# Layer 0 attention: pair sums halved on GpSimd, the join on VectorE left out, eight half rows per four heads summed on TensorE, five probability buffers

## The chip, the cores and the metric

The program runs on the 8 cores of one Trainium2 chip, each core with its own share of the work and no exchange between them. The metric is the device time of the slowest core in microseconds, the median of several executions. A core has a matrix engine (TensorE, PE in the rows; its weight loads are PEld), VectorE (DVE), ScalarE (ACT), GpSimd (POOL) and SyncE (SP), which issues most of the DMA transfers. Each engine runs its own instructions strictly in program order and waits on semaphores.

## The reference

Two cross-attention layers in float32. Layer 0 lets 512 latents attend to 1601 context tokens and themselves (16 heads of 32), followed by an output projection, an RMS norm and an MLP. Layer 1 has 32 query heads over the 1601 tokens and ends in a layer norm. Only layer 0's attention is touched by the change:

```python
h = jnp.concatenate([x, latents], axis=1)                      # 1601 + 512 = 2113 tokens
q = (latents @ q_w + q_b).reshape(b, k_len, NH, DH)
kv = (h @ kv_w + kv_b).reshape(b, p + k_len, NH, DH, 2)
attn = jnp.einsum('bkhd,bnhd->bhkn', q, kmat) / DH
attn = jnp.where(full_mask[:, None, None, :], attn, -jnp.inf)
attn = jax.nn.softmax(attn.astype(jnp.float32), axis=-1)
attn_out = jnp.einsum('bkhn,bnhd->bkhd', attn, v)
```

## The kernel before

A core owns one batch row and 256 of its 512 latents (L = 256). Layer 0 first projects values and keys (to about 130 us of the profile), then walks through 16 heads (about 130 to 283 us), then comes the MLP (`middle`), then layer 1. The heads are the part that matters here. For one head:

- A, 10 of them: score products only to find the row maxima, 424 columns each, into a ring of three PSUM banks (`psR`). VectorE reduces each (T, line 833); N, M, Ma turn the maxima into two rows of the head's query stack.
- B, steps 0 to 4: the transposed scores, four tiles of 128 tokens in one step, and in step 4 only the last 65 tokens (`128*65` in the rows). P: ScalarE's exponentials of one step (line 769) into one of `NPT0` = 4 buffers of 1024 columns.
- W: probabilities times values on TensorE, one step at a time. E copies the head's output.
- The softmax denominators: C, GpSimd adds the two buffers of a pair of steps (line 668, two per head); D, VectorE adds the two pair sums (the join, line 853); F, GpSimd adds the two halves of that 1024-wide sum (line 679); L, GpSimd adds the last 65 tokens (line 685). Per four heads Y sums the rows of the four totals on TensorE with a matrix of ones (line 981, 8 matmuls), R takes reciprocals, X collects the four outputs, Xd multiplies.

Q projects the queries of the next four heads (ScalarE part Qa, VectorE part Qd), J the keys of layer 1. Both use the `psR` ring too, in order, as do M, Y and X.

Keys and queries of a head lie in one of `SLOTS` = 4 stacks. SyncE refills a stack for head h with seven transfers (`stack`, line 619): it waits until the last B step of head h-4 is done and until Qd of the group is done, then issues three copies of queries, three of keys (`later_keys`, from DRAM) and one of the last query rows. The first A of head h waits for all seven to land; Qa of the next group waits until the stacks of the whole group have landed:

```python
sp.wait_ge(s_b, bb[("B", h - SLOTS, STEPS0 - 1)])
pe.wait_ge(s_stack[s], 112 * (h // SLOTS + 1))   # A, qt == c == 0
act.wait_ge(s_stack[s], 112 * g)                 # Qa
```

The order of all this is fixed when the program is built: `plan_heads0` simulates the engines with lengths (`LENGTH0`, hundredths of a microsecond), due times (`due0`, from `PERIOD0`, `LEAD0`, `AFTER0`) and the time `TRANSFER` = 480 after which it takes a stack to be in, and each engine's program is its part of that list. On the chip only the order is left.

Of the kernel before, what the change touches and what calls it, by code (L numbers as in the profile page):

```python
# [86 lines left out]
NPT0, NPT1 = 4, 7  # L87
# [6 lines left out]
PER_HEAD = 2  # L94
NCH = 4
TOTALS = ((0, 3), (1, 3), (0, 0), (1, 0)), ((0, 1), (1, 3), (0, 2), (1, 2))
WK1_ROW = 1

# [36 lines left out]
def order(plan, *kinds):  # L135

    out, n = {}, 0
    for item in plan:
        if item[0] in kinds:
# [5 lines left out]
ENGINES0 = {"PE": ("A", "M", "B", "W", "Y", "X", "J", "Q"), "DVE": ("T", "N", "D", "R", "Xd", "Jd", "Qd"),  # L145
            "ACT": ("P", "Ma", "E", "Ya", "Ja", "Qa"), "POOL": ("C", "F", "L")}
LENGTH0 = {"A": 20, "T": 52, "N": 56, "M": 24, "Ma": 38, "B": 51, "P": 93, "C": 238, "D": 113, "F": 121, "L": 73, "W": 44,
           "E": 30, "Y": 88, "Ya": 30, "R": 86, "X": 92, "Xd": 34, "J": 296, "Ja": 48, "Jd": 55, "Q": 180, "Qa": 38, "Qd": 40}
# [3 lines left out]
PERIOD0, FIRST0, LEAD0, SPREAD0, MAXIMA0 = 827, -89, 1701, 1.263, 686  # L152
AFTER0 = {"W": 541, "P": 1478, "last": -1054, "C": 645, "D": 1921, "F": 2154, "L": 257, "E": -1915, "Y": 876, "X": 916, "R": 1657, "Q": 210}
J_FIRST, J_PERIOD = 102155, 2806


def due0(k, x):

    if k in ("N", "Ma", "Ya", "Xd", "Ja", "Jd", "Qa", "Qd"):
# [11 lines left out]
    if k in "DFLE":  # L171
        return end + AFTER0[k]
    if k == "J":
        return J_FIRST + x[0] * J_PERIOD
    if k == "Q":
        return FIRST0 + 4 * (x[0] - 1) * PERIOD0 + AFTER0[k]
    return FIRST0 + 4 * (x[0] + 1) * PERIOD0 + AFTER0[k]


def plan_heads0():  # L180
# [6 lines left out]
            "C": [(h, i) for h in heads for i in range(PER_HEAD)], **{k: [(h,) for h in heads] for k in ("D", "F", "L", "E")},  # L187
            **{k: [(g,) for g in groups] for k in ("Y", "Ya", "X", "Xd")}, "R": [(g, i) for g in groups for i in range(QT)],
            **{k: [(c,) for c in range(4)] for k in ("J", "Ja", "Jd")}, **{k: [(g,) for g in groups[1:]] for k in ("Q", "Qa", "Qd")}}
# [7 lines left out]
    def stack_in(h):  # L197

        return h < 4 or (done("B", h - 4, FULL0, later=TRANSFER) and done("Qd", h // 4) and (h % 4 or done("Qd", h // 4, later=TRANSFER)))

    def ready(k, x):
# [15 lines left out]
        if k == "P":  # L217
            if not done("B", *x):
                return False
            if x[1] == FULL0:  # L220
                return n < NLAST0 or (done("X", (n - NLAST0) // 4) and done("L", n - NLAST0))
            f = FULL0 * n + x[1] - NPT0
            return f < 0 or (done("W", *divmod(f, FULL0)) and done("C", *divmod(f // 2, PER_HEAD)))
        if k == "C":
            return done("P", n, 2 * x[1] + 1) and (n < 2 or done("F", n - 2))
        if k == "D":
            return done("C", n, 1)
        if k == "F":
            return done("D", n) and (n < 4 or done("Y", n // 4 - 1)) and (n < 12 or done("Q", 3)) and (n != 2 or done("Q", 1))
        if k == "L":  # L230
            return done("F", n) and done("P", n, FULL0)
# [4 lines left out]
        if k == "Y":  # L236
            return done("L", 4 * n + 3)
# [243 lines left out]
def layer0_attention(nc, ctx, ios, keep, sem):  # L481
# [32 lines left out]
    own = sb("chains", [P, 2, 1024])  # L514
# [3 lines left out]
    chains = [own[:, 0, :], own[:, 1, :]]  # L518
    chains += [wv[:, 2 * i:2 * i + 2, :].rearrange("p a n -> p (a n)") for i in range(2)]
# [22 lines left out]
    s_pairs, s_quad, s_fold, s_total, s_sum = (sem("l0_" + n) for n in ("pairs_added", "all_added", "folded", "totals", "sums"))  # L542
# [14 lines left out]
    exps = order(plan, "P")  # L557
    x_mid, (wk1, wv1) = keep["tile_a"], narrow_weights(keep["tile_b"])
# [29 lines left out]
    def totals(h):  # L588

        tile, row = TOTALS[h >= H0 - 4][h % 4]  # L590
        return (wq, wk)[tile][:, row, :]
# [4 lines left out]
    def _(sp):  # L596
# [41 lines left out]
        sp.dma_start(wv1[:, :, :], ios["wv1"]).then_inc(s_wv1_mid, 16)  # L638
        sp.wait_ge(s_quad, H0)
        sp.dma_start(wv[:, 0:2, :], ios["wo0"][:, 0:2, :]).then_inc(s_wo_mid[0], 16)  # L640
        sp.wait_ge(s_fold, H0)
        sp.dma_start(wv[:, 2:4, :], ios["wo0"][:, 2:4, :]).then_inc(s_wo_mid[1], 16)
        sp.wait_ge(s_m, m_uses[("Y", H0 // 4 - 1)])
        sp.dma_start(x_mid[:, 0:QT, :], ios["x"]).then_inc(s_x_mid, 16)

    @block.gpsimd
    def _(pool):
        for s in range(SLOTS):
            pool.memset(kst[0:96, s, N0:N0 + 1].bitcast(F32), 0.0).then_inc(s_pad, 1)
        pool.memset(mz[:, :, :, 0:96].bitcast(F32), 0.0).then_inc(s_zero, 1)  # L650
        for item in plan:

            if item[0] == "U":
                u, n = item[1], unit(item[1])
                pool.wait_ge(s_thi, u + 1)
                pool.tensor_tensor(tok[:, u % 2, 1, :, 0:n], hT[:, :, u * TOK:u * TOK + n], tok[:, u % 2, 0, :, 0:n].bitcast(F32),  # L656
                                   ALU.subtract).then_inc(s_tlo, 1)

            elif item[0] == "C":
                _, h, i = item  # L660
                full = FULL0 * h + 2 * i + 1
# [24 lines left out]

    @block.scalar
    def _(act):
# [13 lines left out]
        for item in plan:  # L702
# [58 lines left out]
            elif item[0] == "P":  # L761
# [3 lines left out]
                if p < FULL0:  # L765
                    if full >= NPT0:
                        act.wait_ge(s_pv, full - NPT0 + 1)
                        act.wait_ge(s_pairs, (full - NPT0) // 2 + 1)
                    act.activation(pt[:, full % NPT0, :], score_banks(n), ACT.Exp, scale=1.0 / D0).then_inc(s_exp, 1)  # L769
                else:  # L770
                    r = rows(T0 - 1, N0)
                    if h >= NLAST0:
                        act.wait_ge(s_m, m_uses[("X", (h - NLAST0) // 4)])
                        act.wait_ge(s_total, h - NLAST0 + 1)
# [10 lines left out]
    def _(dve):  # L785
        dve.memset(ones[:, :], 1.0).then_inc(s_ones, 1)
        for item in plan:
# [61 lines left out]
            elif item[0] == "D":  # L849
                h = item[1]  # L850
                pair, quad = (chains[(PER_HEAD * h + i) % NCH] for i in range(PER_HEAD))
                dve.wait_ge(s_pairs, PER_HEAD * (h + 1))
                dve.tensor_tensor(quad, quad, pair, ALU.add).then_inc(s_quad, 1)
# [13 lines left out]
    def _(pe):  # L867
        for item in plan:
# [108 lines left out]
            elif k == "Y":  # L977
                pe.wait_ge(s_total, 4 * (item[1] + 1))
                for half in range(2):
                    for j in range(4):  # L980
                        mm = pe.matmul(psM[32 * j:32 * j + 32, 0:L], ones[:, :], totals(4 * item[1] + j)[:, half * L:half * L + L],
                                       start=half == 0, stop=half == 1, skip_group_check=True)
# [17 lines left out]
def middle(nc, ctx, ios, keep, sem):  # L1000
# [45 lines left out]
    for_act = [("T", q) for q in range(QT)] + [("H", f) for f in range(NF)] \  # L1046
# [4 lines left out]
    kq = {x: i + 1 for i, x in enumerate([x for x in for_act if x[0] == "Q"])}  # L1051
# [4 lines left out]
    def _(sp):  # L1056
# [17 lines left out]
        sp.wait_ge(s_ones, 1)  # L1074
        copy_keys(sp, kst, k1, 0, s_k1)
# [5 lines left out]
    def _(pool):  # L1081
# [9 lines left out]
        for item in for_act:  # L1091
            if item[0] != "Q":
                continue
            n = kq[item]
            if n == 1:
# [8 lines left out]
    def _(act):  # L1104
        for item in for_act:
# [5 lines left out]
            if k == "Q":  # L1111
# [101 lines left out]
    def _(pe):  # L1213
# [31 lines left out]

        for t in range(EARLY_V - 1):
# [647 lines left out]
```

## Time and profile before

| | us |
|---|---|
| median of 3 runs | 575.9 (572.99 to 576.85) |
| the profiled execution | 575.33 |
| its span, slowest core (core 3) | 573.5 |
| spans of all cores | 567.9 to 573.5 |
| between span and time | 1.8 |

In a timeline row the first two numbers are start and duration in us from the start of the span, then engine, source line, operation, output<-inputs, shape and count; a bracket gives the idle time just before and what ended it. Consecutive instructions of one kind are merged into one row.

### The profile page before, as it was taken

The numbers are of one execution on the slowest core, as the hardware profiler recorded it, in microseconds if no ns is written. First come the engines' busy times: TensorE is split into PE (matmuls) and PEld (weight loads), VectorE is DVE, ScalarE is ACT, GpSimd is POOL, SyncE is SP. The second block draws the span as 40 slices with busy tenths as digits, with TensorE's granted clock in tenths as the row PEclk, the third lists the DMA queues.
The fourth block names the chain that finished last, engine by engine and source line by source line (L and its number), as shares of the span: only waits on it lengthen the run. The fifth ranks groups of instructions, "written<-read, shape, count | busy, mean of one in ns | idle before, by whom it ended". The sixth has DMA issues, their size and how long they took to land. (4 is left out here: it accounts for less than half of the span.)

```text
span 573.5 us, 9783 instructions; the slowest of 8 cores (567.9 to 573.5 us)
## 1 busy us (share of the span) xinstructions
PE 521.0 (91%) x3440; PEld 343.7 (60%) x3440; DVE 413.8 (72%) x1026; ACT 301.0 (52%) x409; POOL 269.5 (47%) x155
## 2 busy tenths in 40 slices
PE   3799999979999989999789998989999999999993
PEld 1588788867665656655368986655545454445331
DVE  0654225535997999994479973887998998988755
ACT  1422221114655645766122223048999999899970
POOL 0311112003785876889304004219679677686511
PEclk9799999997998998999999999969999999999998
DMA  8932169520553534520497744760440431300001
GB/s 204 284 132 73 41 171 196 133 65 12 134 126 75 126 84 115 132 81 1 133 300 223 192 168 61 163 131 3 58 50 9 59 40 21 43 2 1 2 0 38
DMA packets 28158, 55.64 MB, mean 97 GB/s; under 512 B 5597, under 2 KB 17694, under 8 KB 26190
## 3 DMA queue, kind: packets, MB, share of 16 engines
q1 hardware_dynamic: 20190, 47.75, 35.6%
q10 hardware_dynamic: 7920, 7.26, 4.3%
q8 instruction: 28, 0.46, 0.3%
q14 instruction: 20, 0.16, 0.1%
HBM read 36.11 MB, written 7.02 MB: 75 GB/s over the span
## 5 line engine op out<-in xcount | busy, mean ns | idle before, releaser
L1579 DVE CUSTOM_DVE_ANT_0 tile_b<-l_psR,maskN 128x400 f32<-128x400 f32 (+1 forms) x256 | 132.9, 570 | 21.2 <-PE l_psR L1678 20.3
L1494 POOL TENSOR_TENSOR l_pt<-l_pt,l_maskT 128x1024 f32<-128x1024 f32 x50 | 118.0, 2396 | 54.6 <-ACT l_pt L1534 54.6
L833 DVE TENSOR_REDUCE l_acc<-l_psR 128x1 f32<-128x424 f32 (+1 forms) x160 | 85.9, 584 | 9.1 <-PE l_psR L933 8.8
L769 ACT ACTIVATE l_pt<-l_psB 128x1024 f32<-128x1024 f32 x64 | 64.5, 1025 | 39.4 <-PE l_psB L958 38.6
L1678 PE MATMUL l_psR<-split_w,qst 64*128 64x400 f32 (+1 forms) x256 | 75.2, 423 | 5.4 <-DVE l_acc L1579 2.6
L1549 ACT ACTIVATE l_pt<-l_pt 128x1024 f32<-128x1024 f32 (+1 forms) x73 | 75.6, 1065 | 1.2 <-DVE l_pt L1605 0.5
L1678 PEld LDWEIGHTS l_psR<-split_w,qst 64*128 64x128 f32 x256 | 38.7, 190 | 59.4 <-DVE l_acc L1579 49.4
L933 PE MATMUL l_psR<-l_kst,l_qst 128*128 128x424 f32 (+1 forms) x160 | 57.7, 407 | 9.9 <-DVE l_acc L833 4.6
L1731 PE MATMUL l_psO<-l_pt,V 128*32 128x512 f32 (+1 forms) x416 | 59.6, 613 | 0.0
L656 POOL TENSOR_TENSOR l_tok<-hT,l_tok 128x1024 fp32r<-128x1024 f32 (+1 forms) x9 | 18.2, 2025 | 87.7 <-ACT l_tok L745 87.7
L921 PE MATMUL l_psB<-l_wvs,l_tok 128*128 128x512 f32 (+1 forms) x204 | 52.7, 413 | 4.5 <-DVE l_wvs L792 4.5
L730 ACT ACTIVATE tile_c<-l_psR,consts 128x256 fp32r<-128x256 f32 (+1 forms) x27 | 12.4, 459 | 83.9 <-PE l_psR L884 80.6
L1709 PE MATMUL l_psB<-qst,split_w 64*128 64x512 f32 (+1 forms) x208 | 53.9, 438 | 2.7 <-ACT l_pt L1543 1.2
L668 POOL TENSOR_TENSOR l_chains<-l_pt 128x1024 f32<-128x1024 f32 x16 | 39.0, 2438 | 32.9 <-ACT l_pt L769 32.8
L1534 ACT ACTIVATE l_pt<-l_psB 128x1024 f32<-128x1024 f32 x50 | 49.8, 1030 | 4.4 <-PE l_psB L1709 4.4
L921 PEld LDWEIGHTS l_psB<-l_wvs,l_tok 128*128 128x128 f32 (+1 forms) x204 | 39.5, 195 | 15.7 <-POOL l_tok L656 5.7
L958 PE MATMUL l_psB<-l_qst,l_kst 128*128 128x256 f32 (+1 forms) x272 | 47.1, 292 | 0.1
L884 PE MATMUL l_psR<-l_tok,l_wks 128*128 128x256 f32 (+1 forms) x324 | 42.7, 287 | 4.6 <-DVE l_acc L833 4.6
L933 PEld LDWEIGHTS l_psR<-l_kst,l_qst 128*128 128x128 f32 x160 | 29.0, 194 | 28.6 <-DVE l_acc L833 18.6
L884 PEld LDWEIGHTS l_psR<-l_tok,l_wks 128*128 128x128 f32 x324 | 41.5, 196 | 6.5 <-DVE l_acc L833 5.8
L958 PEld LDWEIGHTS l_psB<-l_qst,l_kst 128*128 128x128 f32 (+1 forms) x272 | 42.3, 194 | 3.2 <-ACT l_pt L769 1.3
L668 POOL TENSOR_TENSOR tile_c<-l_pt 128x1024 f32<-128x1024 f32 x16 | 39.0, 2436 | 10.0 <-ACT l_pt L769 10.0
(148 smaller groups left out, 851.2 us busy)
## 6 DMA issues: line engine op xcount, KB each, us to landing
l_kst<-l_later_keys SPq DMA_DIRECT2D x36, 264.1 KB, 4.4
mid_w<-in_w SPq DMA_DIRECT2D x32, 256.0 KB, 4.4
l_later_keys<-tile_c ACTq DMA_DIRECT2D x24, 256.0 KB, 3.8
split_w<-proj SPq DMA_DIRECT2D x48, 100.1 KB, 3.9
l_kst<-proj SPq DMA_DIRECT2D x12, 264.1 KB, 4.5
l_qst<-proj SPq DMA_DIRECT2D x64, 32.0 KB, 1.9
maskN<-in_maskN SPq DMA_DIRECT2D x2, 800.5 KB, 7.6
hT<-in_ctxT SPq DMA_DIRECT2D x2, 800.0 KB, 17.1
```

Of the source, the lines that this page charges most:

```text
L668: pool.tensor_tensor(chains[(PER_HEAD * h + i) % NCH], pt[:, (full - 1) % NPT0, :], pt[:, full % NPT0, :], ALU.add)\
L769: act.activation(pt[:, full % NPT0, :], score_banks(n), ACT.Exp, scale=1.0 / D0).then_inc(s_exp, 1)
L833: dve.tensor_reduce(acc[:, h % 2, qt, c:c + 1], psR[:, ring[at] % NR, 0:w], AX.X, ALU.max).then_inc(s_red, 1)
L884: mm = pe.matmul(psM[:, 0:n], wks[:, a, g - 1, ko * P:(ko + 1) * P], tok[:, u % 2, c, ko, 0:n], start=(ko == 0 and a == c), stop=(ko == KO ...
L921: mm = pe.matmul(psB[0:r, t % 4, :], tok[:, t // 2 % 2, a, ko, t % 2 * P:t % 2 * P + r], wvs[:, c, ko, :], start=(ko == 0 and a == c), sto ...
L933: pe.matmul(psM[:, 0:CH0[c + 1] - CH0[c]], qst[:, s, qt * P:(qt + 1) * P], kst[:, s, CH0[c]:CH0[c + 1]], start=True, stop=True).then_inc(s ...
L958: mm = pe.matmul(score_banks(n)[0:r, at:at + L], kst[:, s, kt * P:kt * P + r], qst[:, s, :], start=True, stop=True)
L1494: pool.tensor_tensor(probabilities(n, r), probabilities(n, r), mask_of(t, r), ALU.add).then_inc(s_padd, 1)
L1549: act.activation(probabilities(n, r), probabilities(n, r), ACT.Exp).then_inc(s_exp, 1)
L1579: dve.tensor_tensor_reduce(junk[:, n % 2, 0:hi - lo], bank(at)[:, 0:hi - lo], maskN[:, qt % QT, lo:hi], 1.0, -3e38, ALU.add, ALU.max, acc[ ...
L1678: pe.matmul(bank(item)[:, 0:CH1[c + 1] - CH1[c]], qst[half, s, qt * P:(qt + 1) * P], kst[half, p % KSLOTS, CH1[c]:CH1[c + 1]], start=True, ...
L1731: mm = pe.matmul(psO[32 * q:32 * q + 32, :], V1[0:r, x, kv, :], pt[0:r, n % NPT1, 512 * e:512 * e + 512], start=(x < 2), stop=(x >= T1 - 2 ...
```

## The change

All of it is in layer 0's heads.

- F becomes two instructions, G (half of the first pair sum) and F (half of the second), both on GpSimd straight behind C. The totals of a head are two rows of 512 columns. D and L are gone; only for the last head does VectorE make the second pair sum (D) and halve it (H).
- Y sums all of it on TensorE: 16 matmuls over eight half rows, and 4 over the last 65 tokens, instead of 8.
- The four chain buffers become two, and the probability buffers go from 4 to 5.
- The order is planned with other lengths and due times, so instructions stand elsewhere on all engines. `TRANSFER` is as before. All four J stay in layer 0 (`EARLY_J = 4`; the new J code in `middle` loops over nothing).
- On SyncE the transfers of `wo0` come earlier and that of `wv1` after the last Y.

```diff
-NPT0, NPT1 = 4, 7
+NPT0, NPT1 = 5, 7
-PERIOD0, FIRST0, LEAD0, SPREAD0, MAXIMA0 = 827, -89, 1701, 1.263, 686
+PERIOD0, FIRST0, LEAD0, SPREAD0, MAXIMA0 = 738, -1434, 1582, 1.038, 1150
...
-            return done("P", n, 2 * x[1] + 1) and (n < 2 or done("F", n - 2))
+            return done("P", n, 2 * x[1] + 1) and (not n or done("FG"[x[1] == 0], n - 1))
...
-        sp.dma_start(wv1[:, :, :], ios["wv1"]).then_inc(s_wv1_mid, 16)
-        sp.wait_ge(s_quad, H0)
...
         sp.dma_start(x_mid[:, 0:QT, :], ios["x"]).then_inc(s_x_mid, 16)
+        sp.dma_start(wv1[:, :, :], ios["wv1"]).then_inc(s_wv1_mid, 16)
...
+                if h:
+                    pool.wait_ge(s_half[i], h)
+                pool.tensor_tensor(pair_sums[:, i, :], pt[:, (full - 1) % NPT0, :], pt[:, full % NPT0, :], ALU.add).then_inc(s_pairs, 1)
+
+            elif item[0] in "FG":
+                h, i = item[1], int(item[0] == "F")
+                pool.wait_ge(s_pairs, pairs[("C", h, i)])
+                wait_for_slot(pool, h)
+                pool.tensor_tensor(halved(h, i), pair_sums[:, i, 0:2 * L], pair_sums[:, i, 2 * L:4 * L], ALU.add).then_inc(s_half[i], 1)
...
-                dve.wait_ge(s_pairs, PER_HEAD * (h + 1))
-                dve.tensor_tensor(quad, quad, pair, ALU.add).then_inc(s_quad, 1)
...
+                for x in range(4):
+                    for j in range(4):
+                        pe.matmul(psM[32 * j:32 * j + 32, 0:L], ones[:, :], halved(4 * g + j, x // 2)[:, x % 2 * L:x % 2 * L + L],
+                                  start=x == 0, stop=False, skip_group_check=True)
+                pe.wait_ge(s_exp, exps[("P", 4 * g + 3, FULL0)])
+                for j in range(4):
+                    mm = pe.matmul(psM[32 * j:32 * j + 32, 0:L], ones[0:r, :], plast[0:r, (4 * g + j) % NLAST0, :],
+                                   start=False, stop=True, skip_group_check=True)
```

TensorE's program around the last B step of head 2 (the row `65x256`) is this before. `l_psR<-l_kst,l_qst` is A, where 418 columns mark the last A of a head; `l_psB` is B, `l_psO` W:

```order
L933 MATMUL l_psR<-l_kst,l_qst 128x424 x2
L958 MATMUL l_psB<-l_qst,l_kst 65x256
L972 MATMUL l_psO<-l_pt,l_V 32x256 x8
L933 MATMUL l_psR<-l_kst,l_qst 128x424 x2
L958 MATMUL l_psB<-l_qst,l_kst 128x256 x4
L933 MATMUL l_psR<-l_kst,l_qst 128x418
L958 MATMUL l_psB<-l_qst,l_kst 128x256 x4
L933 MATMUL l_psR<-l_kst,l_qst 128x424 x2
```

The same place in the changed program:

```order
L982 MATMUL l_psO<-l_pt,l_V 32x256 x8
L943 MATMUL l_psR<-l_kst,l_qst 128x418
L943 MATMUL l_psR<-l_kst,l_qst 128x424
L968 MATMUL l_psB<-l_qst,l_kst 65x256
L943 MATMUL l_psR<-l_kst,l_qst 128x424
L968 MATMUL l_psB<-l_qst,l_kst 128x256 x4
L943 MATMUL l_psR<-l_kst,l_qst 128x424
L982 MATMUL l_psO<-l_pt,l_V 32x256 x8
```

Before, the last A of head 4 (418) and the first of head 5 stand one and two full B steps behind head 2's last B step. Now both stand ahead of it.

VectorE's last rows of the heads before (join at 853, key splits of J at 819, reciprocals at 858, Xd at 864):

```order
L853 TENSOR_TENSOR l_chains<-l_chains 128x1024
L819 SCALAR_TENSOR_TENSOR proj<-l_psR,consts,proj 128x400
L853 TENSOR_TENSOR tile_c<-tile_c 128x1024
L819 SCALAR_TENSOR_TENSOR proj<-l_psR,consts,proj 128x400 x2
L858 RECIPROCAL proj<-proj 128x128 x2
L819 SCALAR_TENSOR_TENSOR proj<-l_psR,consts,proj 128x401
L864 TENSOR_TENSOR attnT<-l_psR,proj 128x256
```

and in the changed program:

```order
L874 TENSOR_TENSOR attnT<-l_psR,proj 128x256
L821 SCALAR_TENSOR_TENSOR proj<-l_psR,consts,proj 128x400 x2
L856 TENSOR_TENSOR l_pair_sums<-l_pt 128x1024
L862 TENSOR_TENSOR l_pair_sums<-l_pair_sums 128x512
L821 SCALAR_TENSOR_TENSOR proj<-l_psR,consts,proj 128x400
L868 RECIPROCAL proj<-proj 128x128 x2
L821 SCALAR_TENSOR_TENSOR proj<-l_psR,consts,proj 128x401
L874 TENSOR_TENSOR attnT<-l_psR,proj 128x256
```

The two joins are replaced by one pair sum and one halving, which follow two of J's key splits.

## Rows read from the trace of the kernel before

**Rows 1.** Heads' stretch, core 3: length; busy PE, PEld, DVE, ACT, POOL; clock; DMA.

```profile
141.00:258.00 117.00, 107.77 (x923) 71.30 (x919) 111.83 (x210) 68.75 (x99) 90.00 (x53) 0.97 0.45 108
```

**Rows 2.** VectorE's groups in the same stretch: busy us, mean ns | idle before.

```profile
L833 DVE TENSOR_REDUCE l_acc<-l_psR 128x1 f32<-128x424 f32 (+1 forms) x135 | 71.5, 583 | 5.1 <-PE l_psR L933 4.8
L853 DVE TENSOR_TENSOR l_chains<-l_chains 128x1024 f32<-128x1024 f32 x7 | 17.7, 2524 | 0.0
L853 DVE TENSOR_TENSOR tile_c<-tile_c 128x1024 f32<-128x1024 f32 x6 | 14.6, 2426 | 0.0
```

**Rows 3.** GpSimd's groups from 130 to 284 us.

```profile
L668 POOL TENSOR_TENSOR l_chains<-l_pt 128x1024 f32<-128x1024 f32 x16 | 39.0, 2438 | 32.9 <-ACT l_pt L769 32.8
...
L679 POOL TENSOR_TENSOR tile_a<-l_chains 128x512 f32<-128x512 f32 x8 | 10.3, 1294 | 9.3 <-DVE l_chains L853 9.3
```

**Rows 4.** Timeline of the last heads.

```profile
258.10 1.20 DVE L853 TENSOR_TENSOR tile_c<-tile_c 128x1024 f32<-128x1024 f32 x1
258.11 3.42 POOL L668 TENSOR_TENSOR l_chains<-l_pt 128x1024 f32<-128x1024 f32 x1
...
265.13 4.12 DVE L853 TENSOR_TENSOR l_chains<-l_chains 128x1024 f32<-128x1024 f32 x1 [5.03 <-POOL l_chains L668]
...
271.40 2.42 POOL L668 TENSOR_TENSOR tile_c<-l_pt 128x1024 f32<-128x1024 f32 x1
...
277.37 0.38 PE L981 MATMUL l_psR<-tile_a,l_ones 128*32 128x256 f32 x1 [2.28 <-POOL tile_b L685]
...
283.30 7.10 PE L1235 MATMUL mid_psV<-tile_c,attnT 128*128 128x512 f32 x16 [0.96 <-PEq L1787]
```

**Rows 5.** Timeline: last B step of head 0, then the stack of head 4.

```profile
140.43 0.28 PE L958 MATMUL l_psB<-l_qst,l_kst 128*65 128x256 f32 x1
...
140.80 1.74 SPq L598 DMA_DIRECT2D l_qst<-proj  x3
...
142.59 1.49 SPq L598 DMA_DIRECT2D l_kst<-l_later_keys  x3
...
144.12 4.85 SPq L598 DMA_DIRECT2D l_qst<-proj  x4
```

**Rows 6.** Landing times of the stack's key copies, then query copies, 140 to 246 us.

```profile
DMA to landing us min/median/max: 3.5/4.4/5.0
...
DMA to landing us min/median/max: 1.8/1.9/5.3
```

**Rows 7.** Timeline: last B step of head 3, then Qa and Qd of heads 8 to 11.

```profile
162.29 0.28 PE L958 MATMUL l_psB<-l_qst,l_kst 128*65 128x256 f32 x1
...
171.81 0.48 ACT L730 ACTIVATE proj<-l_psR,consts 128x256 fp32r<-128x256 f32 x1 [4.58 <-DMA l_qst<-proj]
172.32 0.48 DVE L819 SCALAR_TENSOR_TENSOR proj<-l_psR,consts,proj 128x256 fp32r<-128x256 f32 x1 [0.27 <-ACT proj L730]
```

**Rows 8.** Timelines of TensorE: W of head 1, A and B of heads 13 to 15.

```profile
147.06 1.07 PE L972 MATMUL l_psO<-l_pt,l_V 128*32 128x256 f32 x16
...
252.46 0.55 PE L933 MATMUL l_psR<-l_kst,l_qst 128*128 128x424 f32 x2
...
252.84 0.27 PE L958 MATMUL l_psB<-l_qst,l_kst 128*65 128x256 f32 x1
...
256.34 1.10 PE L958 MATMUL l_psB<-l_qst,l_kst 128*128 128x256 f32 x8
```

**Rows 9.** Busy time and clock in two single microseconds, columns as in Rows 1.

```profile
172.00:173.00 1.00, 0.15 (x1) 0.15 (x2) 0.53 (x2) 0.95 (x3) 0.92 (x2) 1.00 0.00 0
...
175.00:176.00 1.00, 1.00 (x5) 1.00 (x6) 0.49 (x1) 0.18 (x1) 1.00 (x1) 0.50 0.14 39
```

**Rows 10.** Core 5, the same place as Rows 7.

```profile
161.06 0.28 PE L958 MATMUL l_psB<-l_qst,l_kst 128*65 128x256 f32 x1
...
170.80 0.47 ACT L730 ACTIVATE proj<-l_psR,consts 128x256 fp32r<-128x256 f32 x1 [4.80 <-DMA l_qst<-proj]
```

**Rows 11.** Spans and mean clock by core.

```profile
core 5: 571.8 us, clock 0.968
```

More of the change, by code:

```diff
@@ L170, in due0 @@
         return end - PERIOD0 + (2 * pair + 2) * PERIOD0 / STEPS0 + AFTER0[k]
-    if k in "DFLE":
+    if k == "G":
+        return end - PERIOD0 + AFTER0[k]
+    if k in "FE":
         return end + AFTER0[k]
@@ L199, in stack_in, with slots_free @@
         return h < 4 or (done("B", h - 4, FULL0, later=TRANSFER) and done("Qd", h // 4) and (h % 4 or done("Qd", h // 4, later=TRANSFER)))
+    def slots_free(h):
+        return done("Q", 3) if h == 12 else h != 1 or done("Q", 1)
     def ready(k, x):
@@ L236, in ready @@
         if k == "Y":
-            return done("L", 4 * n + 3)
+            return done("H" if n == H0 // 4 - 1 else "F", 4 * n + 3) and done("G", 4 * n + 3) and done("P", 4 * n + 3, FULL0)
         if k == "X":
@@ L541, in layer0_attention @@
     s_rows, s_zero = sem("l0_max_rows"), sem("l0_zeros")
-    s_pairs, s_quad, s_fold, s_total, s_sum = (sem("l0_" + n) for n in ("pairs_added", "all_added", "folded", "totals", "sums"))
+    s_pairs, s_last_pair, s_last_half, s_sum = (sem("l0_" + n) for n in ("pairs_added", "last_pair_added", "last_pair_halved", "sums"))
+    s_half = [sem(f"l0_pair{i}_halved") for i in range(2)]
     s_mg = sem("l0_max_plus_hi")
@@ L557, in layer0_attention @@
     exps = order(plan, "P")
+    pairs = order(plan, "C")
     x_mid, (wk1, wv1) = keep["tile_a"], narrow_weights(keep["tile_b"])
@@ L586, in score_banks, with halved, wait_for_slot @@
         return psB[:, 2 * (n % 2):2 * (n % 2) + 2, :].rearrange("p a n -> p (a n)")
-    def totals(h):
-        tile, row = TOTALS[h >= H0 - 4][h % 4]
-        return (wq, wk)[tile][:, row, :]
+    def halved(h, i):
+        j = 2 * (h % 4) + i
+        if h >= H0 - 4:
+            return (wq[:, 1, :], wq[:, 2, :], wk[:, 2, :], wk[:, 3, :], wq[:, 3, :], wq[:, 0, :], wk[:, 0, :], pair_sums[:, 0, 0:2 * L])[j]
+        return (wk[:, 3, :], wk[:, 0, :], wq[:, 0, :], wq[:, 3, :], wv[:, 0, :], wv[:, 1, :], wv[:, 2, :], wv[:, 3, :])[j]
+    def wait_for_slot(pool, h):
+        if h >= 4:
+            pool.wait_ge(s_m, m_uses[("Y", h // 4 - 1)])
+        if h == 1:
+            pool.wait_ge(s_m, m_uses[("Q", 1)])
+        if h == 2:
+            for slot in range(KOUT):
+                pool.wait_ge(s_kout[slot], 16 * sum(n % KOUT == slot for n in to_dram.values()))
+        if h == H0 - 4:
+            pool.wait_ge(s_m, m_uses[("Q", 3)])
     block = ctx.enter_context(nc.Block())
@@ L850, in _ @@
                 h = item[1]
-                pair, quad = (chains[(PER_HEAD * h + i) % NCH] for i in range(PER_HEAD))
-                dve.wait_ge(s_pairs, PER_HEAD * (h + 1))
-                dve.tensor_tensor(quad, quad, pair, ALU.add).then_inc(s_quad, 1)
+                last = FULL0 * h + FULL0 - 1
+                dve.wait_ge(s_exp, exps[("P", h, FULL0 - 1)])
+                dve.wait_ge(s_half[1], h)
+                dve.tensor_tensor(pair_sums[:, 1, :], pt[:, (last - 1) % NPT0, :], pt[:, last % NPT0, :], ALU.add).then_inc(s_last_pair, 1)
+            elif item[0] == "H":
+                dve.wait_ge(s_last_pair, 1)
+                dve.wait_ge(s_half[0], H0)
+                wait_for_slot(dve, item[1])
+                dve.tensor_tensor(halved(item[1], 1), pair_sums[:, 1, 0:2 * L], pair_sums[:, 1, 2 * L:4 * L], ALU.add)\
+                   .then_inc(s_last_half, 1)
             elif item[0] == "R":
@@ L977, in _ @@
             elif k == "Y":
-                pe.wait_ge(s_total, 4 * (item[1] + 1))
-                for half in range(2):
-                    for j in range(4):
-                        mm = pe.matmul(psM[32 * j:32 * j + 32, 0:L], ones[:, :], totals(4 * item[1] + j)[:, half * L:half * L + L],
-                                       start=half == 0, stop=half == 1, skip_group_check=True)
+                g, r = item[1], rows(T0 - 1, N0)
+                pe.wait_ge(s_half[0], 4 * (g + 1))
+                if g < H0 // 4 - 1:
+                    pe.wait_ge(s_half[1], 4 * (g + 1))
+                else:
+                    pe.wait_ge(s_half[1], H0 - 1)
+                    pe.wait_ge(s_last_half, 1)
+                for x in range(4):
+                    for j in range(4):
+                        pe.matmul(psM[32 * j:32 * j + 32, 0:L], ones[:, :], halved(4 * g + j, x // 2)[:, x % 2 * L:x % 2 * L + L],
[4 more added lines that the diff above has]
+                                   start=False, stop=True, skip_group_check=True)
                 mm.then_inc(s_m, 1)
@@ L1109, in _ @@
             act.wait_ge(s_s, n)
-            if k == "Q":
+            if k == "J":
+                lo, hi = PR0[i], PR0[i + 1]
+                for out in (k1[:, 0, lo:hi], val[:, kq[item] % 2, 0:hi - lo]):
+                    mm = act.activation(out, src[:, 0:hi - lo], ACT.Identity, bias=bk[:, 0:1])
+                mm.then_inc(s_sfree, 1)
+            elif k == "Q":
                 m = kq[item]
@@ L1243, in value @@
             mm.then_inc(s_v, 1)
+        for c in range(EARLY_J, 4):
+            dst, lo, hi = bank_s(("J", c)), PR0[c], PR0[c + 1]
+            for ko in range(KO):
+                mm = pe.matmul(dst[:, 0:hi - lo], wk1[:, ko, :], ctxT[:, ko, lo:hi], start=(ko == 0), stop=(ko == KO - 1))
+            mm.then_inc(s_s, 1)
         for t in range(EARLY_V - 1):
```

86 lines of the change are left out of this document (33 added, 53 removed).

## The prediction

> **What bounds the kernel now.** I read the busy time of the heads' stretch first. From 141 to 258 us VectorE works 111.8 of 117 us [rows 1] and waits only 4.8 us for products in front of its reductions [rows 2]; TensorE's 107.8 us count overlapping pipelined matmuls, so they say less. VectorE is the bound there, and its groups name the part that the change takes: 13 joins of 2.4 to 2.5 us, 32.3 us in all [rows 2]. A join is dear because it and GpSimd's pair sum keep each other out: with GpSimd held off the join takes 1.20 us and the pair sum beside it 3.42; the other way round a join lasts 4.12 us [rows 4]. Without joins VectorE would need about 80 of these 117 us, so it stops being the bound. What is late next?
>
> **The candidates, each from its rows.** One head's length now: the last B step of head 0 ends at 140.7 [rows 5], that of head 13 at 253.1 [rows 8], so 112.4 us for 13 heads, 8.65 each.
>
> GpSimd afterwards: two pair sums of 2.44 and two halvings of 1.29 [rows 3], 7.5 us a head; the last-token addition is gone, and so is its wait for the join. It can keep a pace of 7.5.
>
> TensorE afterwards: two A take 0.38 from their start to that of the next B, 0.19 each; 8 B matmuls take 1.10, of which one's own 0.28 is drain, 0.12 each; two W steps take 1.07 [rows 8]. Ten A, 17 B matmuls, 4 W steps and the maxima's transpose: 1.9 + 2.0 + 2.1 + 0.3 = 6.3 us. Y grows from 16 to 40 instructions (two per matmul), at the pace of W's 16 in 1.07 from 1.0 to about 2.4: 1.3 us for each of four groups, 5.2 in all, on the path only where TensorE is the bound. With Y, X and Q an average head is near 7.5.
>
> SyncE's stacks: this is the one that I think decides. A stack is asked for when the last B step of head h-4 is done, and the first A of head h needs it landed. For head 4 that step ends at 140.71, the third key copy is issued near 143.6 and the seventh copy behind it at 144.1 [rows 5]; with the landing times of rows 6 the stack is in after 143.6 + 4.4 at the earliest, 7.3 us after the step, or after 144.1 + 5.3, 8.7 us. The longest that I see is head 7's: step done at 162.57, Qa released by the landing at 171.81, 9.2 us [rows 7]. I take 8.4, the mean of the three, with 7.3 and 9.2 as ends.
>
> Before, that cost nothing: the list of waits has none of TensorE for a transfer in this stretch, since the first A of head h stands one head and two B steps behind its release (the first order listing), well over 8.65 us. In the changed order it stands just **ahead** of the last B step of head h-3 (the second listing), one head behind its release. TensorE's own work in that head is 6.3 us and the stack takes 8.4. TensorE therefore stops at this A, with that last B step queued behind it, and this step is what releases the next stack. The loop closes on itself: 8.4 for the stack, 0.1 for the wait's end, 0.2 for the A and 0.3 to the end of the B step, **9.0 us a head**, against 8.65 now.
>
> In the changed list this order holds for the stacks of heads 4, 5, 6, 9, 10, 13, 14 and 15. In between stand the groups' query projections: there the A (of heads 7 and 11) follows the step, but needs the ring bank of Q, which Qd frees after Qa has waited for the stack: 8.4 + 0.1 + 0.5 + 0.5 [rows 7] = 9.5 us, and then TensorE's head with Y, 6.3 + 2.4, and 0.3 to its end: 18.5 for two heads. The stacks of heads 8 and 12, asked for after Qd, are just in by then. SyncE's queue itself is not the limit: its seven issues take under 4 us and nothing else stands between.
>
> **The sum, on core 3.** From the last B step of head 0 to that of head 13: 8 x 9.0 + 2 x 18.5 + 8.7 (head 12 to 13, with Y, no stack left to wait for) = 117.7, against 112.4: **+5.3**. Head 0's last step comes later, behind three more A and one more W step: 3 x 0.19 + 0.5 = **+1.1**. The end gains. Now the last pair sum starts on GpSimd at 271.40 and, through join, fold and last-token addition, lets Y start at 277.37, 6.0 us [rows 4]. Then VectorE makes pair sum and half itself, 1.2 [rows 4] and half of that, with GpSimd's part done beside it: 2.0 with the hand-overs, and Y is 1.3 longer: -2.7. GpSimd and VectorE also no longer trade the join at 265 (5.0 idle and 4.1 busy), of which some returns; between -2.7 and -6 I take **-4.0**. The wv1 transfer behind the last Y lies beside reciprocals, Xd and 7.10 us of output projection [rows 4] and costs nothing; were it late, it would be by its landing less those. The fifth buffer lets exponentials run further ahead, and nothing waits for that here. Sum: +2.4.
>
> The slowest core counts. Core 5's head 7 takes 170.80 - 161.34 = 9.5 us [rows 10], 0.3 to 0.4 more than core 3's. In ten such links that is +3.5, from a span 1.7 shorter [rows 11]: +1.8. The profiled time is 575.3, span 573.5 and 1.8 around it; with +2.4 and +1.8 I forecast **579.5**; the profiled execution lies only 0.1% under the median of 575.9, so nothing is added for that. Its own range by the stack's ends: 7.3 gives links of 7.9 and pairs of 17.4, 106.7 in place of 117.7, so 568.5; 9.2 gives 9.8 and 19.3, 125.7, so 587.5.
>
> **Rival 1, the gain comes through.** If stacks land within a head's own work, heads run at the 7.5 us of GpSimd and TensorE: 13 x 7.5 = 97.5, 14.9 less than now; +1.1 at the start, and at the end -2.5, as GpSimd's last sums would be the late ones: about **559**. It needs stacks in under 7 us. For it: the median query copy lands in 1.9 us. Against: the key copies alone put the floor at 7.3 [rows 5, 6], and they are the same transfers afterwards. The Trainium skill (DMA: Bandwidth & Descriptors, section Anatomy of one DMA, for transfers issued by GpSimd) puts a transfer at about 2.0 us plus bytes over 436e3; for 264.1 KB that is an estimate of 2.6 us, with which the stack would be in after 5.5 us and this rival would hold; the row's 4.4 speaks against it.
>
> **Rival 2, slower: TensorE's clock.** At 171 to 172.9 TensorE had nothing to do (busy 0.15 in the second of these microseconds), and at 175 it runs at 0.50 of full clock, 1.2 GHz [rows 9]; the slice stays so for about 3 us, some 1.7 us of work lost. The change puts waits of 2 us and more into most heads. In the eight linked heads the loss hides in the same wait, up to its size of 2.7 us (9.0 less 6.3), apart from 0.3 for the A and B step behind the wait; in the five others it shows. With a fall in three of the five, 8 x 0.3 + 3 x 1.7 = 7.5 on top of the forecast: about **587**. It decides once the clock falls in most heads rather than twice as now. The Trainium skill (TensorE: Matmul & The Clock Gate, section Part 1) says that a throttled array is the default and that activity releases it, which speaks against a change that puts gaps between bursts; by that rule, with such a gap in every head, this rival would be the likeliest; the trace, where most of TensorE's short waits for VectorE pass at full clock, keeps it at a fifth.
>
> **Rival 3, it does not do what it says:** Y, first in line on TensorE, waits for GpSimd's halves and stops the products. At 9.0 us a head GpSimd (7.5) is not behind, so only within rival 1, with four such waits of about a halving (1.29) on its time: 564.
>
> **How the numbers follow.** Forecast 0.61, rival 1 0.14, rival 2 0.20, rival 3 0.05. A measurement of this kernel tells about 1% from no change, 570.1 to 581.7. Of the forecast's 0.61 about 0.04 lies below, 0.17 above. Faster 0.14 + 0.05 + 0.04 = 0.23; slower 0.17 + 0.20 = 0.37; same 0.40. The range takes in the forecast's bounds, rival 2 and part of rival 1's side: 564 to 589; below it lie 0.14, above it 0.04.
>
> **What would show it.** Right: in the changed profile TensorE's idle time is put down to the stack's DMA in front of the first A, some 2 us in eight heads; last B steps 9 us apart; VectorE no longer over 75% busy in 141 to 258; Qa waiting for a DMA at two groups; Y starting soon after the last exponential. Wrong: no wait for a DMA on TensorE, heads 7.5 apart (rival 1); the granted clock under 0.95 from 141 to 258 with heads over 9.5 apart (rival 2); Y idle for GpSimd (rival 3). What would break the argument as a whole is a stack time that falls with the new order.

## Result and profile after

The changed kernel takes 583.25 us (median of 4 runs, 582.04 to 584.76) against 576.38 for the kernel before beside it (4 runs, 572.99 to 577.87): a ratio of 1.0129, interval 1.0078 to 1.0180. It is slower, by 1.3%. The forecast was 579.5. In some executions the cores of one die run at a lower clock and take longer; ratios leave these out. The profiled execution took 582.04 us, with a span of 580.2 on core 2, the slowest; the groups of rows below are core 2's.

First the busy time of the heads' stretch and of the end behind it. Columns as in [rows 1]: length; busy PE, PEld, DVE, ACT, POOL, each with its count; granted clock; DMA share; GB/s.

```profile
142.00:262.00 120.00, 105.12 (x949) 71.78 (x949) 80.33 (x189) 66.89 (x96) 88.80 (x51) 0.96 0.44 105
262.00:290.00 28.00, 27.00 (x240) 15.38 (x239) 10.81 (x21) 14.02 (x22) 19.81 (x12) 1.00 0.18 53
```

VectorE, 111.83 of 117 us before [rows 1], works 80.33 of 120. The joins are gone and no engine is at its limit, yet the heads take longer. The groups show that the pieces cost what they did [rows 2, 3], and the idle time in front of VectorE's reductions shows who is late now: TensorE, 34.2 us in place of 4.8.

```profile
L835 DVE TENSOR_REDUCE l_acc<-l_psR 128x1 f32<-128x424 f32 (+1 forms) x128 | 70.9, 590 | 35.1 <-PE l_psR L943 34.2
...
L682 POOL TENSOR_TENSOR l_pair_sums<-l_pt 128x1024 f32<-128x1024 f32 x25 | 58.7, 2370 | 10.3 <-ACT l_pt L772 10.3
L688 POOL TENSOR_TENSOR tile_c<-l_pair_sums 128x512 f32<-128x512 f32 x12 | 15.5, 1310 | 0.0
```

What does TensorE wait for? The list of waits of 142 to 262 us (engine, line, releaser; us in total, times, longest):

```profile
POOL tile_b L688 <- PE l_psR L1001: 13.8, 2, 7.1
...
PE l_psR L943 <- issue: 11.1, 8, 2.4
...
POOL tile_a L688 <- PE l_psR L1001: 7.1, 1, 7.1
...
ACT proj L733 <- DMA l_qst<-proj: 5.6, 2, 3.1
```

L943 is A. Its wait for the stack stands there as "issue", with no releaser named; only Qa's (L733) is put down to the transfer. So the place has to be read from the timeline: TensorE first, then SyncE's queue, around the last B steps of heads 1 and 2 (the matmuls of `128*65`).

```profile
148.45 0.46 PE L943 MATMUL l_psR<-l_kst,l_qst 128*128 128x418 f32 x1
150.62 0.43 PE L943 MATMUL l_psR<-l_kst,l_qst 128*128 128x424 f32 x1 [1.71 <-issue]
150.89 0.28 PE L968 MATMUL l_psB<-l_qst,l_kst 128*65 128x256 f32 x1
...
157.04 0.46 PE L943 MATMUL l_psR<-l_kst,l_qst 128*128 128x418 f32 x1
159.93 0.43 PE L943 MATMUL l_psR<-l_kst,l_qst 128*128 128x424 f32 x1 [2.43 <-issue]
160.19 0.28 PE L968 MATMUL l_psB<-l_qst,l_kst 128*65 128x256 f32 x1
```

```profile
151.26 2.35 SPq L617 DMA_DIRECT2D l_qst<-proj  x3
153.65 1.51 SPq L617 DMA_DIRECT2D l_kst<-l_later_keys  x3
155.20 0.51 SPq L617 DMA_DIRECT2D l_qst<-proj  x1
```

The loop as forecast: the last B step ends at 151.17, the next stack is issued from 151.26, and TensorE stands still from 157.5 until the first A of the head that needs it at 159.93; 0.26 us later comes the last B step of the next head, 9.3 us after the one before. Taken from the landing records, the first A of heads 4, 5, 6, 9, 10, 13, 14 and 15 starts about 0.1 us behind its stack's last landing, on nearly all cores. Before, the same landings lay 0.8 to 5.4 us ahead of it. The stack itself took as long before as after: a mean of 8.3 to 9.0 us by core before, 8.4 to 8.9 after.

There is also something that the forecast had only as a rival: stretches at half clock. Core 2 around that second wait, columns as above:

```profile
158.00:159.00 1.00, 0.00 (x0) 0.00 (x0) 0.13 (x1) 0.00 (x0) 1.00 (x1) 1.00 0.42 84
...
161.00:162.00 1.00, 1.00 (x7) 0.45 (x10) 0.97 (x6) 0.63 (x1) 1.00 (x2) 0.50 0.12 33
```

In single microseconds from 141 to 262, the eight cores together had 6 such stretches before and have 27 now, 3 to 5 on each core.

The end gained about what was forecast, though not by the forecast's parts (see below). Against [rows 4]: VectorE makes the last pair sum (L856) and its half (L862) while GpSimd makes the other half, and the output projection follows.

```profile
278.86 1.82 DVE L856 TENSOR_TENSOR l_pair_sums<-l_pt 128x1024 f32<-128x1024 f32 x1 [0.28 <-ACT l_pt L772]
279.67 2.14 POOL L688 TENSOR_TENSOR tile_b<-l_pair_sums 128x512 f32<-128x512 f32 x1
281.90 0.69 DVE L862 TENSOR_TENSOR l_pair_sums<-l_pair_sums 128x512 f32<-128x512 f32 x1 [1.23 <-POOL tile_b L688]
...
282.74 0.38 PE L997 MATMUL l_psR<-tile_a,l_ones 128*32 128x256 f32 x1
...
289.97 1.52 PE L1267 MATMUL mid_psV<-tile_c,attnT 128*128 128x512 f32 x3 [0.96 <-PEq L1824]
```

From the end of head 15's last B step to the output projection it is 10.9 us on each core, against 14.7 to 14.8 before on six and 16.3 to 16.4 on two: 4.2 us less in the mean.

### The profile page after: what moved, and what is told of

The parts are those of the page before. It is cut to its first block and busy times, and to the rows that moved or that the text cites. A ratio compares the mean times of both kernels' runs of the same rounds, so it can differ in the third digit from the quotient of the medians.

```text
span 580.2 us, 9958 instructions; the slowest of 8 cores (571.9 to 580.2 us)
## 1 busy us (share of the span) xinstructions
PE 522.2 (90%) x3536; PEld 347.6 (60%) x3536; DVE 382.6 (66%) x1012; ACT 301.9 (52%) x409; POOL 273.5 (47%) x153
## 5 line engine op out<-in xcount | busy, mean ns | idle before, releaser
L835 DVE TENSOR_REDUCE l_acc<-l_psR 128x1 f32<-128x424 f32 (+1 forms) x160 | 89.0, 590 | 38.0 <-PE l_psR L943 37.1
L682 POOL TENSOR_TENSOR l_pair_sums<-l_pt 128x1024 f32<-128x1024 f32 x31 | 72.9, 2374 | 40.4 <-ACT l_pt L772 40.4
L943 PE MATMUL l_psR<-l_kst,l_qst 128*128 128x424 f32 (+1 forms) x160 | 58.6, 402 | 15.7 <-issue 11.1
L772 ACT ACTIVATE l_pt<-l_psB 128x1024 f32<-128x1024 f32 x64 | 63.1, 1023 | 16.2 <-PE l_psB L968 16.1
L733 ACT ACTIVATE tile_c<-l_psR,consts 128x256 fp32r<-128x256 f32 (+1 forms) x27 | 12.3, 456 | 84.4 <-PE l_psR L894 81.0
L1571 ACT ACTIVATE l_pt<-l_psB 128x1024 f32<-128x1024 f32 x50 | 49.7, 1029 | 4.5 <-PE l_psB L1746 4.5
L943 PEld LDWEIGHTS l_psR<-l_kst,l_qst 128*128 128x128 f32 x160 | 30.4, 199 | 28.6 <-issue 13.8
L1751 PE MATMUL l_psB<-l_maskP,l_place 64*128 64x512 f32 x248 | 38.5, 397 | 0.0
```

The lines of the kernel that those rows point to most:

```text
L682: pool.tensor_tensor(pair_sums[:, i, :], pt[:, (full - 1) % NPT0, :], pt[:, full % NPT0, :], ALU.add).then_inc(s_pairs, 1)
L835: dve.tensor_reduce(acc[:, h % 2, qt, c:c + 1], psR[:, ring[at] % NR, 0:w], AX.X, ALU.max).then_inc(s_red, 1)
L943: pe.matmul(psM[:, 0:CH0[c + 1] - CH0[c]], qst[:, s, qt * P:(qt + 1) * P], kst[:, s, CH0[c]:CH0[c + 1]], start=True, stop=True).then_inc(s ...
```

## Experiments

**Theory 1** is the forecast's: the order puts the first A so near behind the request for its stack that the stack's time sets the length of a head. **Theory 2**: TensorE's falls to half clock are what makes it slower. **Theory 3**: GpSimd's waits for Y (20.9 us in the list above) and Y's 12 further matmuls (24 more instructions in the trace) are. A *link* is the way from one head's last B step to the next head's. All ratios are to the kernel before, run beside.

This table gathers what the timelines, landing records and single microseconds of all eight cores show: the distance from the last B step of head 0 to that of head 13 (mean of the cores), the time from a last B step to the landing of the stack that it releases (range of the cores' means), and the stretches at half clock in the heads, of all cores together.

| kernel | us | heads 0 to 13 | stack | half clock |
|---|---|---|---|---|
| before | 576.38 | 111.3 | 8.3 to 9.0 | 6 |
| changed | 583.25 | 121.7 | 8.4 to 8.9 | 27 |
| keys first | 564.97 | 103.4 | 6.7 to 6.9 | 0 |
| planned with 8.8 us | 568.59 | 105.9 | 8.5 to 8.8 | 0 |
| released later | 637.26 | 174.4 | 13.8 to 14.1 | 95 |
| filler | 581.38 | 119.3 | 8.4 to 8.8 | 1 |
| before, keys first | 574.46 | 109.8 | 6.9 to 7.3 | 2 |
| keys first, planned with 7.2 us | 562.95 | 102.4 | 6.8 to 7.2 | 0 |
| four buffers | 585.29 | 122.8 | 8.4 to 9.1 | 30 |

**A shorter stack, order unchanged.** Keys are asked for before queries:

```diff
+            for r, part in enumerate((0, 1, 0)):
+                copy(kst[32 * r:32 * r + 32, s, 0:N0], later_keys[g - 1, q, part, :] if g else khl[q, part, :]).then_inc(s_stack[s], 16)
             for r, part in enumerate((0, 0, 1)):
                 copy(qst[32 * r:32 * r + 32, s, :], qhl[q, part, :]).then_inc(s_stack[s], 16)
-            for r, part in enumerate((0, 1, 0)):
-                copy(kst[32 * r:32 * r + 32, s, 0:N0], later_keys[g - 1, q, part, :] if g else khl[q, part, :]).then_inc(s_stack[s], 16)
```

> Only the order inside a stack changes: the three key copies are asked for ahead of the three query copies. In the trace before the change the first query copy was issued at 140.80 and the first key copy at 142.59, so the keys are asked for 1.8 us sooner; every engine's list is as in the changed kernel. Theory 1 (the loop of stack and first A sets the head's length): the stack comes in 1.2 to 1.8 us sooner, and 10 to 12 links shrink by as much until GpSimd's and TensorE's 7.5 us a head stop them: 565 to 572 us in place of 583. Theory 2 (the falls of TensorE's clock are what makes it slower; 3 to 6 a core now against 0 to 2 before): the waits shrink but don't vanish, a fall or two fewer: 579 to 583. Theory 3 (GpSimd's waits for Y and TensorE's 24 further matmuls in Y are what makes it slower): neither changes, 582 to 585.

Measured 564.97 us, ratio 0.982 (0.9795 to 0.9846): 18 us under the changed kernel, by theory 1 and a little more. The stack came in 1.9 us sooner (8.7 to 6.8). Core 2, SyncE's queue and then TensorE:

```profile
143.30 1.26 SPq L617 DMA_DIRECT2D l_kst<-l_later_keys  x3
144.60 2.42 SPq L617 DMA_DIRECT2D l_qst<-proj  x4
```

```profile
142.92 0.28 PE L968 MATMUL l_psB<-l_qst,l_kst 128*65 128x256 f32 x1
...
149.90 0.43 PE L943 MATMUL l_psR<-l_kst,l_qst 128*128 128x424 f32 x1 [0.17 <-issue]
150.17 0.28 PE L968 MATMUL l_psB<-l_qst,l_kst 128*65 128x256 f32 x1
```

The step ends at 143.20, A starts at 149.90, and of the wait of 2.4 us 0.17 is left; the link is 7.25 us. The A of heads 4, 5, 6, 10, 14 and 15 still starts 0.1 us behind the landing, so the loop has become shorter and not gone. Y and GpSimd's place behind it had not moved, so theory 3 falls. The stretches at half clock went with the waits; what they cost by themselves is the filler run's question.

**The same stack, another order.** The planner is told 8.8 us:

```diff
-SWITCH0, TRANSFER = 11, 480
+SWITCH0, TRANSFER = 11, 880
```

> One number changes: the order is planned with 8.8 us for a stack in place of 4.8. The first A of a head then stands behind step 0 or 1 of the head before the previous one's successor, that is 2 to 4 steps later than in the changed kernel (head 4's behind step 2 of head 2, where it stood behind step 3 of head 1); stacks themselves are as they were. Theory 1: TensorE's waits for stacks nearly vanish, heads come 7.5 to 8.2 us apart, 566 to 574 us. Theory 2: with the waits the clock's falls go as well, but only what they cost comes back, some 4 to 5 us: 577 to 580. Theory 3: Y stands two steps later, so GpSimd waits longer for it: 583 to 590.

Measured 568.59 us, 0.9892 (0.9862 to 0.9923). Stacks take 8.5 to 8.8 us as they did, but in 85 of the 96 stacks of the eight cores the A now lies 0.2 to 2.5 us behind the landing, and TensorE's own row of waits at A, 11.1 us above, is gone but for 1.2 on the slowest core, core 7. Its busy time and clock, and that wait:

```profile
141.00:247.00 106.00, 104.36 (x963) 67.91 (x955) 80.65 (x189) 68.22 (x96) 88.48 (x50) 1.00 0.51 116
```

```profile
PE l_psR L943 <- issue: 1.2, 1, 1.2
```

The planner moved other instructions too (three of the four Y stand two steps later), so this run by itself does not single out A. Together with the first, which left the order as it was, it does: it is neither the stack alone nor the change's work on the engines, but where the order puts A against the stack.

**A longer stack.** It is asked for behind step 1 of the next head:

```diff
-                sp.wait_ge(s_b, bb[("B", h - SLOTS, STEPS0 - 1)])
+                sp.wait_ge(s_b, bb[("B", h - SLOTS + 1, 1)])
```

> Each stack from head 4 on is asked for later: after step 1 of the following head in place of the last step of its own; in the changed kernel's trace the one ends 2.9 us behind the other in most heads (2.9 to 5.1). All else as in the changed kernel. Theory 1: each link grows by 2.9 or a little more, 11 links, +32 to +40: 613 to 624 us. Theory 2: longer gaps, the clock falls in nearly every head, 10 falls at 1.2 to 1.7 us: 590 to 600. Theory 3: nothing waits for the stack that isn't waiting for something else: 583 to 588.

Measured 637.26 us, 1.108 (1.1045 to 1.1114): more than any theory gave. The direction is theory 1's, far over theory 2's and 3's. The delay was mis-sized: taken from the changed kernel as 2.9 us (over all cores and heads it is 3.5 there), it is 5.2 here (stack time 13.9 against 8.7). The step that releases now comes 4.4 to 4.7 us behind the last B step in most heads and 6.9 to 9.4 in four, and it is reached at half clock: on core 2, behind head 1's last B step, for 3.5 of 4.6 us. Core 2's waits, and its heads at a mean clock of 0.82:

```profile
PE l_psR L943 <- issue: 41.2, 10, 5.0
```

```profile
141.00:312.00 171.00, 121.76 (x952) 80.24 (x950) 81.13 (x188) 66.08 (x94) 88.15 (x49) 0.82 0.30 72
```

The heads grew by 52.7 us, from 121.7 to 174.4, and ten times 5.2 (eight links and two pairs) is 52: in sum the links grow by what the stack grows. How much of the 5.2 is the clock's, with 11 to 12 falls a core, can't be told from this run.

**The clock alone.** Matmuls that nothing reads fill the wait:

```diff
                 if qt == c == 0:
+                    if h in (4, 5, 6, 9, 10, 13, 14, 15):
+                        for _ in range(8):
+                            pe.matmul(psM[:, 0:CH0[1] - CH0[0]], qst[:, (h - 3) % SLOTS, 0:P],
+                                      kst[:, (h - 3) % SLOTS, CH0[0]:CH0[1]], start=True, stop=True)
                     pe.wait_ge(s_stack[s], 112 * (h // SLOTS + 1))
```

> Eight matmuls whose result nothing reads (an old head's maxima, 424 columns each, into the bank that the first A is about to overwrite) stand ahead of TensorE's wait for the stack in the eight heads where that A stands ahead of a last B step; 8 x 0.19 = 1.5 us of work inside a wait of about 2.2 us. Stacks and order unchanged. This keeps TensorE at work in the wait. Theory 1: the loop stays, links 8.6 to 9.0: only the falls' share is given back, 578 to 582 us. Theory 2: falls of the clock from 3 to 6 a core down to the 0 to 2 of before, and with them all of the 7 us: 575 to 578. Theory 3: TensorE's work counts, 8 x 1.5 on top: 590 to 595.

Measured 581.38 us, 1.0110 (1.0067 to 1.0152), theory 1's figure. The falls are gone, 27 to 1, and the cores' mean clock, 0.961 to 0.966 in the changed kernel, is 0.968 to 0.982, but only some 2 us come back, less than the two intervals can tell apart. In the one profiled execution of each (the filler's is the fastest of its four), the heads take 119.3 us in place of 121.7, so 2.4 of the 10.4 us by which they had grown. Core 2's heads, and one wait:

```profile
142.00:262.00 120.00, 116.00 (x1060) 82.82 (x1050) 82.14 (x192) 70.09 (x100) 92.41 (x51) 1.00 0.45 111
```

```profile
164.12 1.68 PE L941 MATMUL l_psR<-l_kst,l_qst 128*128 128x424 f32 x8
166.36 0.46 PE L947 MATMUL l_psR<-l_kst,l_qst 128*128 128x424 f32 x1 [0.56 <-DMA l_qst<-proj]
166.66 0.27 PE L972 MATMUL l_psB<-l_qst,l_kst 128*65 128x256 f32 x1
```

TensorE is now busy 116 of 120 us at full clock and little is faster for it; what is left of the wait is here named as what it is, the stack's transfer. The Trainium skill (TensorE: Matmul & The Clock Gate, section Part 1) says that activity releases the throttle; this run agrees with it, 27 stretches against 1.

The filler is not free everywhere, so the 2.4 us leave out a part of what the falls cost. For heads 9 and 13 the wait was short: the stack lands 0.1 to 0.6 us behind the A before, and 1.7 us of filler hold the head's first A up. Core 2, head 9, whose stack landed at 193.37:

```profile
192.87 1.71 PE L941 MATMUL l_psR<-l_kst,l_qst 128*128 128x424 f32 x8
194.42 0.36 PE L947 MATMUL l_psR<-l_kst,l_qst 128*128 128x424 f32 x1
```

On all cores these two A start 0.8 to 1.3 us behind their landing, where it was 0.1 without filler: 1.8 us a core for both. With that given back, an estimate for the falls is 2.4 + 1.8, some 4.2 of the 10.4 us. The larger part stays with theory 1 either way.

**The control: the same copies in the kernel before,** same edit as the first.

> The same edit as in the first experiment, key copies ahead of query copies, in the kernel before the change. Theory 1 (the stack sets the pace only where the first A stands so early that it waits for it): before, only the two groups' query projections wait for a stack (Qa at heads 7 and 11), so at most 2 x 1.8 us come back: 571.5 to 576 us. Rival (the order of the seven copies helps by itself, wherever the first A stands, and the first experiment's gain says nothing of the change): 10 links or more gain 1.5, as far as VectorE's 112 of 117 us lets them; 562 to 569 us.

Measured 574.46 us, 0.9974 (0.9948 to 1.0000): theory 1. The stack is as much shorter there, 6.9 to 7.3 us, and gains next to nothing, since no A waits. What moves is the group's Qa at heads 4 and 5: from the last B step of head 3 to that of head 5 it is 18.9 us on every core, where it was 19.1 to 21.3, and the six falls of the clock, five between 172 and 175 us and one at 226, are gone; two stand at 186 to 187. VectorE stays the bound, core 1:

```profile
141.00:244.00 103.00, 93.89 (x823) 62.06 (x821) 100.71 (x189) 62.04 (x90) 79.50 (x47) 1.00 0.52 120
```

**Both.** Keys first, and `TRANSFER` = 720:

> The changed kernel with key copies first, and the order planned with 7.2 us for a stack (the first experiment measured 6.7 to 6.9 from last B step to landing). The first A's move later only where they waited: those of heads 4, 5, 6, 10, 14 and 15 now stand behind step 0 of head h-2. Theory 1: the waits that the first experiment still showed (0.1 us from landing to first A in seven heads) go, links of 7.2 to 7.9 become 7.0 or so, where GpSimd (89.5 busy of 103 us) and TensorE (99.5) are the next bounds: 2 to 4 us off the first experiment's 565.0, 561 to 563. Rival (in the first experiment TensorE and GpSimd were the bound already): 564 to 566.

Measured 562.95 us, 0.9774 (0.9730 to 0.9819), the fastest of all: 2.3% under the kernel before and 2.0% under it with keys first. In 88 of 96 stacks the A no longer starts at the landing (the first experiment left six such heads, not the seven of the expectation), and TensorE is nearly full, core 7:

```profile
142.00:244.00 102.00, 100.55 (x946) 68.01 (x939) 79.36 (x188) 66.40 (x94) 88.31 (x50) 1.00 0.52 121
```

TensorE works 100.55 of 102 us, 98.47 in the first experiment on the same core. That TensorE is the bound now is read from this and not tested by a run. The run's interval touches that of the first experiment; that the 2 us between them are real is not shown.

**One part undone: four probability buffers,** lists as in the changed kernel:

```diff
-NPT0, NPT1 = 5, 7
+NPT0, NPT1 = 4, 7
...
-            f = FULL0 * n + x[1] - NPT0
+            f = FULL0 * n + x[1] - 5
```

> One part undone: four probability buffers again, with every engine's list as in the changed kernel. Theory 1: the exponentials have slack as long as the stack holds the heads at 9 us; within 1% of the changed kernel's 583.25, 581 to 587 us. Rival (the fifth buffer carries part of the change's gain on VectorE, exponentials would wait for pair sums of 2.4 us): one wait of about 0.5 us more a head, 590 us or more.

Measured 585.29 us, 1.0153 (1.0097 to 1.0208): no difference from the changed kernel's 1.0129 that can be told. The exponentials wait for GpSimd's pair sums a little, which they did not at all with five, core 2:

```profile
ACT l_pt L772 <- POOL l_pair_sums L682: 2.7, 2, 1.4
```

## Why the prediction was right, and where not

**What bounds: right.** VectorE went from 96% to 67% of the stretch, no engine took its place, and the length of eight links and two pairs is set by the request, the landing and the A between two last B steps. The first two experiments move the two ends of that loop, one with the order unchanged and one with the stack unchanged, and each takes the slowdown away; the control shows that the stack is no cost where A stands later.

**Links of 9.0 us: right in the middle, uneven in size.** The median of the eight links is 8.8 to 9.65 us by core. Where no stretch at half clock falls among them (filler) it is 8.8 to 9.5. The stack's ends of 7.3 to 9.2 held its means, not the longest single ones of these links (up to 9.6). The growth lies here: before, these eight took 7.9 us each in the mean and not the 8.65 of all 13 heads, since the two pairs took 20.5 and 19.1. So the eight links grew by 11.0 us together, the pairs shrank by 1.6, and head 12 to 13 grew by 1.0.

**Pairs of 18.5 us:** the second measured 18.5 to 18.7, the first 18.7 to 19.6 and on one core 21.0.

**Head 12 to 13, 8.7 us:** 8.8 on three cores, 9.9 to 10.3 on five, where a fall of the clock lies in it and no stack covers it; 1.1 to 1.5 each, forecast at 1.7. In the linked heads a fall can hide, as rival 2's terms had it: behind the wait of 2.43 us W runs at half clock and the link is 8.6 us all the same.

**Head 0, +1.1:** its last B step ends at 139.5 before and 140.5 after, means of the cores; +1.0. The cores scatter from 139.3 to 142.4.

**The end, -4.0:** -4.2 in the mean of the cores, but by two misses that cancel, which is luck. From the last pair sum's start to Y it was to fall from 6.0 to 2.0 us, and took 3.9 (278.86 to 282.74): the pair sum lasted 1.82 where 1.2 was forecast, and VectorE's half waited 1.23 for GpSimd's. The rest, 1.3 us that the trade of the join was to return, is about 3: that pair sum now starts 0.2 us ahead of the end of the last B step (core 2), where it started 2.9 behind it (core 3). How much of this is the join's is not shown. Y's growth of 1.3 is right (1.07 to 2.37).

**What failed: the sum left the falls of the clock at nothing, and its last step, "the slowest core counts", had the wrong reason.** The cores' 13 heads took 121.7 us in the mean where the sum has 117.7. Rival 2 was weighed as an alternative where it came on top, at a third to a little over half of its price of 7.5: 2.4 us by the filler run as it stands, some 4.2 with the filler's own cost taken off. And core 3 was a poor measure of before: two of the six falls were on it, and its 112.4 us are 1.1 above the mean of the cores. So its own heads grew by 6.2, to 118.6, for +5.3 forecast, while the mean grew by 10.4, and cores 0 and 7 reached 125.0 and 124.8.

The 1.8 for the slowest core rested on core 5, whose one link was 0.3 to 0.4 longer. In the changed kernel core 5 has the second shortest span (574.5), so that this term brought the forecast nearer is luck. Nor do the heads alone choose the slowest core: core 0 ends its own 1.8 us later than core 2, but behind the start of the output projection core 2 needs 290.3 us and core 0 287.2.

Summed over the cores' means, 1.0 (head 0) + 10.4 + 0.1 (heads 13 to 15) - 4.2 is 7.3, of which the part behind the output projection takes back 1.0 (289.0 to 288.0 us): rounding apart, the 6.2 by which the mean span rose. The median time rose by 6.9, and 3.6 was forecast.

**Rival 1** fell with its condition (stacks took 8.4 us and more in the cores' means). The estimate of 5.5 from the Trainium skill (DMA: Bandwidth & Descriptors, section Anatomy of one DMA), whose fit is for transfers issued by GpSimd where these are SyncE's, is met in no run, not even with keys first, at 6.7. When the wait is taken away the gain does come, but to 563, not 559: 13 heads take 102.4 us with TensorE nearly full, where 97.5 was forecast. TensorE's 6.3 us for a plain head is near (the shortest links take 6.4), its average of 7.5 was too little, as the pairs with Q and Y take 18.0 even there.

**Rival 3** has the wait the other way round: it is not Y that waits for GpSimd's halves but GpSimd's halvings for Y (7.1 us at the longest), as they write into the rows that Y reads. It costs nothing while the stack is late: the first experiment left Y's place as it was, and 12.2 us of those waits, and was 18 us faster.

**What would show it:** one sign was named wrongly. TensorE's idle time is not put down to the stack's DMA but to "issue"; whoever had gone by that row alone would have dropped the right theory. In the filler run, where work stands right ahead of the wait, the transfer is named.

## What to carry to other kernels

Taking 32 of 112 us off the bounding engine can make a kernel slower if the new order brings a request nearer to its use: before believing a shorter list, look for each transfer at what releases it, how long it takes in the trace, and how much of the order lies between release and first use. A planner's constant for a transfer (4.8 us here, 8.4 to 8.9 in the traces) is a forecast like any other and is checked against landings after each change. Within a group of transfers that must all land, ask for the large ones first.

## What the runs showed of the hardware that was not expected

Seven transfers, the same bytes on the same queue: with the three key copies ahead of the queries all were in 6.7 to 6.9 us behind the step, with queries ahead 8.4 to 8.9. The gain, 1.9 us, is most of the 2.1 us by which the keys' issue moved (in the mean of all stacks the first key copy was issued 2.2 us behind the step with queries first, 0.1 with keys first).

Eight matmuls without use in each of eight waits took the stretches at half clock from 27 to 1 and changed the time by 0.3%, which the intervals can't tell from nothing; with the filler's own cost the falls come to some 4 of the 10.4 us by which the heads had grown. A clock that falls because TensorE waits is here more a sign of the wait than the cause of the loss: it costs where nothing else is waited for (1.1 to 1.5 us from head 12 to 13) and little where the next wait hides it.
